# Local attention: weigh projected values in small products instead of inputs in wide ones, and take half of the exponentials by head on ScalarE

## The edit

The value projection is formed (`project_v`: two products of 128x512 for each tile), and the softmax weighs the projected values (`weigh_values`): 128 products of 32x64 with 32x32 for each tile, on eight tiles of the array. The output projection takes `wo` directly, with two heads stacked in the 128 rows, so eight products for each half instead of sixteen. `M` and what forms it go. The factor 8 of the scores moves into the table of the rotation. In the second and third of four slots (`by_head`) VectorE subtracts and sums only the lower eight heads; for the upper eight ScalarE does one exponential for each head straight from PSUM, with the negative maximum as bias and the sum as a second output. The inversion of the sums moves to the beginning of the next slot. Weights for values and output are double-buffered.

```diff
+def by_head(T):
+
+    return T % NT in (1, 2)
+
+
+def exp_count(T):
+
+    return sum(9 if by_head(k) else 1 for k in range(T))
...
-            def transpose_x(T):
-
+            def project_v(T, i):
                 it, t = tile_at(T)
-                ps = bank_g("x", T)
-                nc.tensor.transpose(ps[:, 0:128], xs[:, it % 2, W + 128 * t:W + 128 * t + 128], ident[:]).then_inc(g_full, 1)
+                if i == 0 and T % (NT * B) == 0:
+                    pe.wait_ge(ld["wv"], 16 * (it // B + 1))
+                nc.tensor.matmul(bank_g("v", T, i)[:], xs[:, it % 2, W + 128 * t:W + 128 * t + 128], wv[(it // B) % 2][:, S * i:S * i + S],
+                                 start=True, stop=True).then_inc(g_full, 1)
...
-            def weigh_inputs(T):
+            def weigh_values(T):
 
                 pe.wait_ge(pt_done, T + 1)
-                pe.wait_ge(g_free, gi["x", T] + 1)
-                pe.wait_ge(xw_moved[T % 2], 32 * (T // 2 + 1))
+                pe.wait_ge(g_free, gi["v", T, 1] + 1)
+                pe.wait_ge(v_moved[T % 2], 32 * (T // 2 + 1))
                 ps = [bank_g("z", T, w) for w in range(4)]
-                for half in range(2):
-                    for w in range(4):
-                        rows = slice(W * w, W * w + W)
-                        last = nc.tensor.matmul(ps[w][:], xw[rows, T % 2, half, :], PT[rows, :, half, :], start=half == 0, stop=half == 1,
-                                                tile_position=(W * w, 0))
-                        if half == 1:
-                            last.then_inc(g_full, 1)
+                for j in range(HP):
+                    for half in range(2):
+                        for e in range(2):
+                            for w in range(4):
+                                rows = slice(W * w, W * w + W)
+                                c = DH * (2 * j + e)
+                                last = nc.tensor.matmul(ps[w][DH * e:DH * e + DH, W * j:W * j + W], V[rows, T % 2, half, c:c + DH],
+                                                        PT[rows, 8 * e + j, half, :], start=j == 0 and half == 0, stop=half == 1,
+                                                        tile_position=(W * w, DH * e), skip_group_check=True)
+                                if (j, half, e) == (HP - 1, 1, 1):
+                                    last.then_inc(g_full, 1)
 
             def attention_out(it, half, part):
                 if part == 0:
                     pe.wait_ge(g_free, gi["z", NT * it + 2 * half + 1, 3] + 1)
-                    if it // B:
-                        pe.wait_ge(g_free, gi["m", it // B, 1, 1] + 1)
+                    if it % B == 0 and half == 0:
+                        pe.wait_ge(ld["wo"], 16 * (it // B + 1))
                     bank_o("attn", it, half)
-                for h in range(8 * part, 8 * part + 8):
-                    last = nc.tensor.matmul(ps_o[:, 0:256], M[(it // B) % 2][:, h, :], zT[:, h, 256 * half:256 * half + 256],
-                                            start=h == 0, stop=h == H - 1)
+                for j in range(HP // 2 * part, HP // 2 * part + HP // 2):
+                    last = nc.tensor.matmul(ps_o[:, 0:256], wo[(it // B) % 2][:, j, :], zT[:, j, 256 * half:256 * half + 256],
+                                            start=j == 0, stop=j == HP - 1)
                 if part == 1:
...
+            def take_v(T, i):
+                if T and i == 0:
+                    act.wait_ge(v_moved[(T - 1) % 2], 32 * ((T - 1) // 2 + 1))
+                nc.scalar.copy(V[:, T % 2, 1, S * i:S * i + S], full_g("v", T, i)[:]).then_inc(g_free, 1)
...
             def seed_scores(T):
                 act.wait_ge(sub_done, T)
+                if by_head(T - 1):
+                    act.wait_ge(exp_done, exp_count(T))
                 src = mask[:, 0 if T % NT == 0 else 1]
                 for e in range(2):
                     last = nc.scalar.copy(ps_s[:, e], src)
@@ -1444,12 +1418,20 @@
 
             def exps(T):
                 act.wait_ge(sub_done, T + 1)
-                nc.scalar.activation(P[:, T % 2], P[:, T % 2], ACT.Exp, scale=QK_SCALE).then_inc(exp_done, 1)
+                heads = slice(0, 8 if by_head(T) else H)
+                nc.scalar.activation(P[:, T % 2, heads, :], P[:, T % 2, heads, :], ACT.Exp).then_inc(exp_done, 1)
+
+            def upper_exps(T):
+                if T >= 2:
+                    act.wait_ge(rden_done, T - 1)
+                for h in range(8, H):
+                    nc.scalar.activation(P[:, T % 2, h, :], ps_s[:, 1, h - 8, :], ACT.Exp, bias=neg_max[:, T % 2, h:h + 1],
+                                         accum_out=den[:, T % 2, h:h + 1]).then_inc(exp_done, 1)
 
             def take_z(T, w):
                 _, t = tile_at(T)
                 q0 = 128 * t + W * w
-                nc.scalar.copy(zT[:, :, q0:q0 + W], full_g("z", T, w)[:].rearrange("p (h q) -> p h q", h=H)).then_inc(g_free, 1)
+                nc.scalar.copy(zT[:, :, q0:q0 + W], full_g("z", T, w)[:, 0:W * HP].rearrange("p (j q) -> p j q", j=HP)).then_inc(g_free, 1)
...
+                    upper_exps(T)
                 if is_tile(T) and is_tile(T + 1):
                     seed_scores(T + 1)
...
                 dve.wait_ge(s_full, T + 1)
-                nc.vector.tensor_reduce(ss_max[:], s, AX.X, ALU.max).then_inc(max_done, 1)
+                if T >= 2:
+                    dve.wait_ge(exp_done, exp_count(T - 1))
+                nc.vector.tensor_reduce(neg_max[:, T % 2], s, AX.X, ALU.max, negate=True).then_inc(max_done, 1)
                 dve.wait_ge(max_done, T + 1)
                 if T >= 2:
                     dve.wait_ge(pt_done, T - 1)
-                nc.vector.tensor_tensor(P[:, T % 2], s, each(ss_max[:]).broadcast_to([128, H, 2 * W]), ALU.subtract).then_inc(sub_done, 1)
+                n = 8 if by_head(T) else H
+                nc.vector.tensor_tensor(P[:, T % 2, 0:n], s[:, 0:n], each(neg_max[:, T % 2, 0:n]).broadcast_to([128, n, 2 * W]),
+                                        ALU.add).then_inc(sub_done, 1)
 
             def sums(T):
-                dve.wait_ge(exp_done, T + 1)
-                nc.vector.tensor_reduce(den[:], P[:, T % 2], AX.X, ALU.add).then_inc(den_done, 1)
+                n = 8 if by_head(T) else H
+                dve.wait_ge(exp_done, exp_count(T) + 1)
+                if T >= 2:
+                    dve.wait_ge(rden_done, T - 1)
+                nc.vector.tensor_reduce(den[:, T % 2, 0:n], P[:, T % 2, 0:n], AX.X, ALU.add).then_inc(den_done, 1)
+
+            def invert_sums(T):
                 dve.wait_ge(den_done, T + 1)
-                nc.vector.reciprocal(rden[:, T % 2], den[:]).then_inc(rden_done, 1)
+                dve.wait_ge(exp_done, exp_count(T + 1))
+                if T >= 2:
+                    dve.wait_ge(norm_done, T - 1)
+                nc.vector.reciprocal(rden[:, T % 2], den[:, T % 2]).then_inc(rden_done, 1)
...
                 values = ffn_at("value", T)
+                if is_tile(T - 1):
+                    invert_sums(T - 1)
                 if is_tile(T):
                     maxima(T)
```

More of the change, by code:

```diff
@@ L442, in tensor @@
                     project_q_or_k(k, n, copied)
-            for chunk in range(4):
-                local.first_values(chunk, bank_d()).then_inc(d_full, 1)
             pe.wait_ge(s_const, 4)
@@ L669, in vector @@
                     rotate(1, k, n)
[L670 to L673, removed]
             def body(b, old, cur, new):
@@ L785, in bank_uses @@
         if 0 <= T < NTILE:
-            use(g, "x", T)
+            for i in range(2):
+                use(g, "v", T, i)
         if ffn_at("gate", T) is not None:
@@ L789, in bank_uses @@
                 use(g, "gate", ffn_at("gate", T), k)
-        if next_values(T):
-            for e in range(2):
-                use(g, "m", *next_values(T), e)
         for it, half, part in out_chunks(T):
@@ L820, in local_layers @@
         wqk = always.place("wqk", [128, 2 * H * DH])
-        wvT = always.place("wvT", [128, HP, D])
-        wo = always.place("wo", [128, HP, D])
-        M = [always.place("M0", [128, H, D])]
+        wv = [always.place(f"wv{k}", [128, H * DH]) for k in range(2)]
+        wo = [always.place(f"wo{k}", [128, HP, D]) for k in range(2)]
         w1 = always.place("w1", [128, 2 * FI])
@@ L837, in local_layers @@
         xs2 = early.place("xs2", [128, S])
-        xw = early.place("xw", [128, 2, 2, D])
+        V = early.place("values", [128, 2, 2, H * DH])
         xnT = early.place("xnT", [128, S])
@@ L851, in local_layers @@
         rn = early.place("rn", [128, 2, 2 * H])
-        ss_max = early.place("ss_max", [128, H])
-        den = early.place("den", [128, H])
+        neg_max = early.place("neg_max", [128, 2, H])
+        den = early.place("den", [128, 2, H])
         rden = early.place("rden_l", [128, 2, H])
@@ L870, in local_layers @@
         s_c, s_init, s_initv = sem("b_const_loaded"), sem("b_init"), sem("b_init_vector")
```

(49 more changed lines are left out.)

40 lines of the change are left out of this document (11 added, 29 removed).

## The program it belongs to

```python
def attn_layer(x, Wqkv, qs, ksc, Wo):
    q, k, v = jnp.split(x @ Wqkv, 3, -1)
    q, k, v = (sh(q), sh(k), sh(v))              # 16 heads of 64
    q = l2norm(q) * qs
    k = l2norm(k) * ksc
    q = q * cos * scale + rotate_half(q) * sin * scale
    k = k * cos * inv + rotate_half(k) * sin * inv
    # windows of 32 queries, each with its own 32 keys and the 32 before
    sim = jnp.einsum('bhwie,bhwje->bhwij', bq, bk2) * QK_SCALE
    sim = jnp.where(mask, -jnp.finfo(sim.dtype).max, sim)
    attn = jax.nn.softmax(sim, -1)
    out = jnp.einsum('bhwij,bhwje->bhwie', attn, bv2)
    return out.transpose(0, 2, 1, 3).reshape(b, n, INNER) @ Wo

for i in range(DEPTH):
    x = attn_layer(shift_tokens(x), Wqkv[i], q_scale[i], k_scale[i], Wo[i]) + x
    x = ffn_layer(shift_tokens(x), ln_g[i], ln_b[i], W1[i], b1[i], W2[i], b2[i]) + x
```

## The kernel as it stood

| | before |
|---|---|
| profiled execution | 1833.0 us, span 1831.2 us |
| TensorE busy | 1736.3 us (95%), 19999 matmul instructions |
| weight loads | 1009.7 us (55%), 20000 instructions |
| VectorE busy | 1684.0 us (92%) |
| ScalarE busy | 1334.8 us (73%) |
| GpSimd busy | 1212.4 us (66%) |
| output projection (`ps_o<-zT,M`) | 1504 instructions, 342.6 us busy |
| weighing (`ps_g<-PT,xw`) | 1536 instructions, 193.7 us busy |
| scores (`ps_s<-kT,qT`) | 12288 instructions, 147.0 us busy |
| chain that ended last | PE 62%, DVE 21%, ACT 6%, issue 5%, POOL 3% |

### Profiler output for the unedited kernel

How to read it: one execution, slowest core, us unless ns; L and a number is a source line. 1 busy time by engine, 2 the same in 40 slices (tenths; PEclk the granted TensorE clock), 3 DMA queues, 4 the chain that set the end, 5 groups by cost and what they waited for, 6 DMA issues and landing times.

```text
span 1831.2 us, 49096 instructions
## 1 busy us (share of the span) xinstructions
PE 1736.3 (95%) x19999; PEld 1009.7 (55%) x20000; DVE 1684.0 (92%) x1540; ACT 1334.8 (73%) x2554; POOL 1212.4 (66%) x894
## 2 busy tenths in 40 slices
PE   7999997779999999999999999999999999999997
PEld 3233332446666656666666566666666666666665
DVE  6787886999999999999999999999999999999974
ACT  0465674767788778877887788778877887888753
POOL 3011114969698777877777877769877788777741
PEclk8699999899999999999999999999999999999999
DMA  5121211000011001110011010101100110001000
GB/s 167 53 62 46 63 39 37 7 11 16 13 48 42 17 9 33 48 42 9 18 28 47 13 43 16 28 12 49 42 16 9 32 48 16 9 18 28 14 13 24
DMA packets 61559, 58.87 MB, mean 32 GB/s; under 512 B 12912, under 2 KB 52016, under 8 KB 61344
## 3 DMA queue, kind: packets, MB, share of 16 engines
q1 hardware_dynamic: 61344, 55.83, 10.6%
HBM read 32.80 MB, written 4.39 MB: 20 GB/s over the span
## 4 chain that ended last, share of the span: by engine, by line
PE 62%; DVE 21%; ACT 6%; issue 5%; POOL 3%; DMA 1%; SPq 0%; DVEq 0%; POOLq 0%; ACTq 0%
PE ps_o L1237 11%; PE ps_g L1181 10%; PE ps_g L1225 9%; PE ps_s L1212 6%; PE ps_g L1190 4%; DVE rot L1623 4%; DVE ss L1601 4%; PE ps_g L1269 3%; PE ps_s L372 3%; PE ps_f L1283 3%; PE ps_o L389 3%; PE ps_g L367 3%; DVE ss_max L1575 2%; DVE PT L1591 2%; DVE den L1583 2%
## 5 line engine op out<-in xcount | busy, mean ns | idle before, releaser
L1058 POOL TENSOR_TENSOR rsin<-qk,scaled_tab 128x1024 f32<-128x1024 f32 x192 | 457.7, 2406 | 18.0 <-PE ps_s L372 13.5
L1181 PE MATMUL ps_g<-wqk,xs 128*128 128x512 f32 x768 | 405.0, 610 | 18.5 <-ACT qk L1405 11.0
L1237 PE MATMUL ps_o<-zT,M 128*128 128x256 f32 x1504 | 342.6, 381 | 0.0
L1452 ACT COPY zT<-ps_g 128x512 f32<-128x512 f32 x384 | 196.4, 597 | 182.2 <-PE ps_g L1225 182.2
L1237 PEld LDWEIGHTS ps_o<-zT,M 128*128 128x128 f32 x1504 | 284.8, 191 | 69.2 <-issue 33.5
L1190 PEld LDWEIGHTS ps_g<-ident,rot 128*128 128x128 f32 x1536 | 190.9, 142 | 215.6 <-issue 148.8
L1082 POOL TENSOR_TENSOR Pl<-Pl,rden_l 128x1024 f32<-128x1024 f32 x96 | 184.5, 1922 | 163.3 <-DVE rcos L1616 140.8
L1405 ACT COPY qk<-ps_g 128x512 f32<-128x512 f32 x376 | 225.3, 599 | 69.8 <-PE ps_g L1181 59.3
L1190 PE MATMUL ps_g<-ident,rot 128*128 128x128 f32 x1536 | 231.5, 274 | 10.7 <-ACT xnT L1476 10.0
L1616 DVE TENSOR_TENSOR rcos<-rcos,rsin 128x2048 f32<-128x2048 f32 x96 | 221.7, 2310 | 12.0 <-POOL rsin L1058 2.2
L1609 DVE TENSOR_TENSOR rcos<-qk,scaled_tab 128x2048 f32<-128x2048 f32 x96 | 223.8, 2331 | 9.7
(11 more groups left out here) (165 smaller groups left out, 2754.3 us busy)
## 6 DMA issues: line engine op xcount, KB each, us to landing
wqk<-in_wqk SPq DMA_DIRECT2D x24, 256.0 KB, 4.0
xs<-xF SPq DMA_DIRECT2D x168, 32.0 KB, 1.9
Q<-q_parts SPq DMA_DIRECT2D x48, 96.0 KB
K<-k_parts SPq DMA_DIRECT2D x48, 96.0 KB
xw<-xw SPq DMA_DIRECT2D x96, 48.0 KB, 1.9
wvT<-in_wvT SPq DMA_DIRECT2D x6, 512.0 KB, 3.9
wo<-in_wo SPq DMA_DIRECT2D x6, 512.0 KB, 4.5
scaled_tab<-in_tab SPq DMA_DIRECT2D x24, 128.0 KB
```

What stands on the lines that cost most here:

```text
L1058: nc.gpsimd.tensor_tensor(r4[:, :, :, e, :], n4[:, :, :, 1 - e, :], sin[:, :, :, e, :].broadcast_to([128, 2, H, DH // 2]), ALU.mult).then_ ...
L1181: nc.tensor.matmul(bank_g("qk", T, j)[:], xs[:, it % 2, W + 128 * t:W + 128 * t + 128], wqk[:, S * j:S * j + S], start=True, stop=True).th ...
L1237: last = nc.tensor.matmul(ps_o[:, 0:256], M[(it // B) % 2][:, h, :], zT[:, h, 256 * half:256 * half + 256], start=h == 0, stop=h == H - 1)
L1452: nc.scalar.copy(zT[:, :, q0:q0 + W], full_g("z", T, w)[:].rearrange("p (h q) -> p h q", h=H)).then_inc(g_free, 1)
```

## A guess before measuring

The prediction took TensorE to bound the kernel (busy 250.65 of 256 us), VectorE close behind. Weighing +90, value weights' products -11 and shorter waits for VectorE -30 made about +50 us: 1875 us, range 1815 to 1930.

## Timing with the edit

The edit cost 33.3% of the run time.

The changed kernel takes 2437.39 us, the median of four runs (2432.92 to 2445.64), against 1828.85 us for the kernel before in the same runs: a ratio of 1.333 (95% interval 1.328 to 1.337), 609 us slower. That is 6.3 us in each of the 96 tiles.

A forecast was written before the change was run, and what follows sets the result against it.

The forecast's parts named there:

- 11.6 ns a pair: Weighing: rate read from the scores, 128 instructions in 1.48 us, giving 2.96 us a tile for 256 instructions.
- the 90 us forecast for the weighing: Weighing on TensorE: from 2.00 to 2.96 us, about +0.95 us a tile, +90 us over 96 tiles.
- 8 ns a pair: Weighing, rival: 32 streamed columns make small products cheaper, weighing near 2.0 us, kernel 1800 us; faster by over 0.3%: 0.25.
- 4 us for slower weight loads: Weighing, rival: 64-column weights load slower than the scores' 32, kernel about 1950 us; no chance of its own given.
- Value projection and output projection: TensorE, each tile: value projection about +1.7 us, output projection halved from sixteen instructions, -1.8 us; the two cancel.
- The products that formed `M`: TensorE: products of the two value weights go, 160 instructions at 2.3/32 us, -11 us.
- The transposes of the inputs: TensorE, each tile: one small instruction that goes too, given no price.
- The relief of VectorE: VectorE spared 58 us over 48 tiles, so TensorE's waits for it shrink by some 30 us at most.
- ScalarE has room: ScalarE takes two more copies and eight small exponentials, with half as large copies of weighed values; no cost forecast.

## Review

### Why the prediction was wrong

The prediction was 1875 us (1815 to 1930), and the kernel takes 2437 us. The direction was right, the size wrong by a factor of more than ten: +609 us instead of about +50.

**Main cause.** The change turns one tile's weighing from 16 matmul instructions into 256, each with a weight load, directly ahead of the scores' 128. TensorE gets through them faster than they arrive. The changed kernel's trace shows it stopping after 225 pairs, 1.86 us, and after 127 more, 2.55 us, with 127 pairs between stops wherever the boundary between the two products falls, and going on 2.4 us after the start of a 16 KB packet of the instruction queue each time. All 146 distances between its longer stops are multiples of 128 pairs, less 0 to 5, so the stops come where blocks of instructions end, and not where products do. Over the kernel these stops are 192 us in the weighing and 146 us in the scores, 338 of the 609 us. The cause is shown by the numbers of four runs: 128 such products added to the kernel before, with nothing else of the change, cost 578 us; 32 of them cost 57 us, a tenth of it for a quarter; the 128 in two runs, one ahead of the output projection and one behind it, had 55 us of stops instead of 194 (they still cost 484 us, of which about 98 are waits of a new kind, for banks that ScalarE had not emptied); and the changed kernel with a quarter of the weighing's instructions, for as many columns (three quarters of the heads' values left out of the sum), took 1886 us, 551 less. Moving the weighing ahead of the output projection took the stop out of the scores (0.3 us of it left in 700, from 50) but gained only 68 us: the stops in the weighing grew (83 us in 700, from 65), most of them with the transfers of the values beside them, and TensorE's waits for ScalarE went from 38 to 96 us over the kernel.

**The second cost follows from the first.** Behind the stops the granted clock is at its lower level, 1.2 GHz: in one slot it was 1.00 through the first stop, fell in the second, was 0.52 in the 4.3 us of work behind that, and then 1.00 again for 7.4 us. Unchanged work slowed: the projection of queries and keys 507 us instead of 405, the scores 221 instead of 147, the transposes of the rotated tile 268 instead of 232, one feed-forward product 69 instead of 49. That is 232 us. The Trainium skill ("TensorE: Matmul & The Clock Gate", "Part 1: The HAM clock gate") states that the low clock is the default and activity releases it. The trace agrees: of the 78 falls of the clock between 600 and 2320 us, 50 lie within a stop of over 1 us and 28 within 1.5 us behind one, and each time it came back while TensorE worked. That the clock follows from idling rather than from the small products is supported by two runs: with 32 products added to the kernel before the granted clock stayed at 1.00 from 1000 to 1700 us, and with the 128 added in two runs, waits for ScalarE slowed the output projection behind them from 343 to 397 us.

**The step that failed: the weighing was priced as a number of pairs times a rate from too short a run, and nothing was set down for TensorE standing still.** The prediction read 11.6 ns a pair from the scores and multiplied it by 256. As the price of a pair it was good: 2.43 us for 225 is 10.8 ns, so about 2.8 us for the weighing, where 2.96 us was forecast. But the scores' 128 pairs had stood alone between slow, wide products, which leave time for the next block of instructions to arrive, and a measured rate was carried past the length at which it had been seen. What the runs showed in place of the 90 us forecast for the weighing is 116 us more busy time, 332 us more of stops, and 232 us of slow clock on work that had not changed. The only hint of it in the trace of before was a few idle times of up to 0.8 us marked issue ahead of the scores, 6 us in all. The rivals that the prediction named, 8 ns a pair or 4 us for slower weight loads, were both rates again; neither was a supply that runs out. (The second was also summed too low: at 4 us a tile the prediction's own terms give about 1975 us, not 1950.)

**The terms that held.** Value projection and output projection do nearly cancel: +185 us against 343 - 180 = -163 us busy. The products that formed `M` were 12 us, as forecast (11), and 4 us more in the dense part. The transposes of the inputs, which the prediction let go without a price, were 29 us.

Adding up, by the profiled spans (604 us apart): TensorE is idle 309 us more, +332 of stops and some -23 of other waits, and busy 296 us more. The busy groups are the weighing itself 310 - 194 = +116, slow clock +232, projections +22, `M` and the input transposes -45, and small groups -10; these make 315 us, and the groups overlap each other by 20 us more than before.

**The relief of VectorE was worth nothing.** The prediction credited up to 30 us for half of a subtraction and half of a sum in every second slot. But in the kernel before TensorE's waits for VectorE were 14 us over the whole execution, and those for ScalarE 55. VectorE is busy 67% in the changed kernel and waits for TensorE; with all exponentials whole the kernel took 2433.79 us, the same within the interval. "ScalarE has room" was wrong as well, on a smaller scale: in the changed kernel with a quarter of the weighing's instructions, which was still 61 us slower than the kernel before, TensorE waited 137 us for ScalarE instead of 55, 46 of them ahead of the value projection for a bank to be emptied. Its stops were 62 us. Whether the two additional copies or the exponentials by head make ScalarE late there, no run here takes apart.

**Left open.** Whether other transfers lengthen a stop: in the changed kernel the 33 stops with over 100 KB of them within 1.5 us of the instruction packet's start last 2.07 us, the other 114 last 1.74 us. This is a comparison within the trace; no run took the transfers away. It is a small part, 33 x 0.33 = 11 us here, and the kernel before with 128 products added, which moves no values, stops as well, 1.87 us at the 65 of 75 stops without such traffic. Also open is why a packet is not fetched earlier, when the wide products ahead of the weighing leave time for it; the traces show when packets start, not what starts them.

### What to carry to other kernels

Before wide products are cut into many small ones, count the instructions that then stand in one run, with what is behind them, and not only the time of each: here 110 to 266 pairs of weight load and matmul ran at 11 ns a pair, depending on where in a block of 128 they began, and every 128 beyond them cost nearly 2 us of standing still. Look in the trace for idle time marked issue inside a group of equal instructions, and for equal counts between such breaks that ignore where one product ends and the next begins. If such a run can't be avoided, make each instruction carry more columns, or put wide work between runs, and see that the banks which the earlier run needs are already free.

### What the runs showed of the hardware

- TensorE's instructions arrived in packets of 16 KB, 3.9 to 4.1 us apart around the stops of two slots (of 264 distances between 600 and 2320 us none is under 3.3 us, and 32 are under 3.5), each good for about 128 pairs of weight load and matmul; at 10.8 ns a pair these last 1.4 us. The Trainium skill ("Runtime: NRT & Kernel Launch", section "Instruction fetch mechanics") says that fetching is hidden, because dispatch is slower than the fill. Here it was not: 338 us of stops in one kernel, and the measurement decides.
- The stops themselves last about 1.8 us (147 of them, 267 us), but the slow clock that comes with them costs time in the work behind. In the kernel before with 128 products added in one run, the 16 wide matmuls behind the stop took 311 us over the kernel instead of 194.
- Instruction packets come later beside other transfers. With 512 KB of values moving, a packet came 3.7 us after the run of small products had begun, and 1.9 us after without. With the weighing moved ahead of the output projection, the 65 stops with such traffic lasted 2.46 us and the other 18 1.81. No run took the transfers away.
- The granted clock does not fall with every stop: in one slot it was 1.00 through 1.86 us of standing and the 127 pairs behind it, and fell 0.4 us into the next stop.
